# Cross attention's V projection from high and low weights side by side, with V's bias added after the weighing

**Profile.** How to read it: one execution, slowest core, us unless ns; L and a number is a source line. 1 busy time by engine, 2 the same in 40 slices (tenths; PEclk the granted TensorE clock), 3 DMA queues, 4 the chain that set the end, 5 groups by cost and what they waited for, 6 DMA issues and landing times. The chain is left out here.

```text
span 4316.2 us, 141948 instructions
## 1 busy us (share of the span) xinstructions
PE 3770.2 (87%) x63182; PEld 2934.8 (68%) x63182; DVE 2332.2 (54%) x6124; ACT 1780.5 (41%) x3676; POOL 809.0 (19%) x519
## 2 busy tenths in 40 slices
PE   7999998669993999999857899999945699999988
PEld 5877786547772787787535577777724577877865
DVE  4555554465445566666555355555543366665642
ACT  3555553212221454554322355555422244545531
POOL 1111110016771111111220011111021111111100
PEclk9999999679996999999977999999976899999998
DMA  2111110028994112121220111111015512121201
GB/s 85 33 48 41 41 33 13 8 73 295 351 344 155 56 51 71 51 73 35 70 50 21 54 37 48 33 48 41 10 28 187 197 56 69 51 72 49 58 11 34
DMA packets 126575, 332.48 MB, mean 77 GB/s; under 512 B 34896, under 2 KB 72288, under 8 KB 122224
## 3 DMA queue, kind: packets, MB, share of 16 engines
q1 hardware_dynamic: 110272, 285.25, 20.3%
q0 software_dynamic: 12960, 35.41, 2.2%
q10 hardware_dynamic: 2736, 2.75, 0.2%
HBM read 288.00 MB, written 26.96 MB: 73 GB/s over the span
## 5 line engine op out<-in xcount | busy, mean ns | idle before, releaser
L640 DVE CUSTOM_DVE_ANT_0 banks<-banks,x_shade 128x384 f32<-128x384 f32 (+2 forms) x1024 | 558.2, 608 | 496.0 <-PE banks L547 496.0
L644 DVE TENSOR_REDUCE x_pm<-banks 128x4 f32<-128x1536 f32 (+2 forms) x256 | 467.8, 1827 | 470.0 <-PE banks L547 470.0
L768 ACT ACTIVATE x_kT<-banks,x_bk 128x384 f32<-128x384 f32 (+2 forms) x512 | 304.7, 595 | 886.8 <-PE banks L588 886.8
L753 ACT ACTIVATE x_pe<-banks 128x384 f32<-128x384 f32 (+1 forms) x1024 | 474.4, 551 | 207.7 <-PE banks L534 207.7
L487 POOL TENSOR_TENSOR x_cl<-xnT,x_ch 128x1601 fp32r<-128x1601 f32 x60 | 218.0, 3633 | 1701.6 <-ACT x_ch L758 1701.6
L575 PE MATMUL banks<-x_wh,x_ch 128*128 128x256 f32 (+1 forms) x1664 | 522.6, 314 | 11.1 <-ACT x_pl L753 2.4
L753 ACT ACTIVATE x_pl<-banks 128x384 f32<-128x384 f32 x1024 | 419.9, 498 | 162.0 <-PE banks L534 162.0
L534 PE MATMUL banks<-x_q,x_kT 32*128 32x128 f32 x13312 | 473.4, 274 | 1.8 <-issue 1.7
L575 PE MATMUL banks<-x_wh,x_cl 128*128 128x256 f32 (+1 forms) x1664 | 469.3, 282 | 0.5 <-issue 0.4
L575 PE MATMUL banks<-x_wl,x_ch 128*128 128x256 f32 (+1 forms) x1664 | 467.2, 281 | 1.4 <-issue 1.4
L547 PE MATMUL banks<-x_kT,x_q 32*128 32x384 f32 (+2 forms) x4096 | 436.8, 499 | 23.7 <-DVE x_v L678 10.6
(11 more groups left out here) (376 smaller groups left out, 5925.1 us busy)
## 6 DMA issues: line engine op xcount, KB each, us to landing
e_w<-in_L_pack SPq DMA_DIRECT2D x127, 608.0 KB, 5.6
xnT<-in_ctxT SPq DMA_DIRECT2D x64, 800.5 KB, 4.4
x_raw<-in_ctxT SPq DMA_DIRECT2D x60, 800.5 KB, 5.8
e_w<-in_L_pack SPq DMA_DIRECT2D x21, 1154.0 KB, 7.7
x_shade<-mask_rows SPq DMA_DIRECT2D x64, 192.0 KB, 3.4
e_yt<-routed_y SPq DMA_DIRECT2D x8, 1024.0 KB, 6.9
x_shade<-mask_rows SPq DMA_DIRECT2D x32, 256.0 KB, 3.3
a_swap<-a_raw SPq DMA_DIRECT2D x64, 128.0 KB, 2.3
```

The source lines that it names most:

```text
L640: ins = nc.vector.tensor_tensor_reduce(scored_keys, scored_keys, shade[:, lo:hi], 1.0, -3.4e38, ALU.add, ALU.max, pm[:, c, j, g:g + 1])
L644: nc.vector.tensor_reduce(pm[:, c, :, g], net.quads[1 - k % 2][:, :, 0:hi - lo], AX.X, ALU.max).then_inc(max_done, 1)
L753: nc.scalar.activation(probabilities(j, lo, hi).rearrange("p t q -> p (t q)"), sets[k % 2][j][:, 0:(hi - lo) * P], ACT.Exp).then_inc(exp_d ...
L768: nc.scalar.activation(kT[:, c, lo:hi], sets[k % 2][key_bank(k)][:, 0:hi - lo], ACT.Identity, bias=col[:, c:c + 1]).then_inc(k_taken, 1)
```

**Old kernel.**

| | us |
|---|---|
| median of 3 runs | 4323.92 (4323.83 to 4332.31) |
| the profiled execution | 4318.08 |
| its span | 4316.2 |
| PE busy in the span (share) | 3770.2 (87%) |
| PEld, weight loads | 2934.8 (68%) |
| DVE (VectorE) | 2332.2 (54%) |
| ACT (ScalarE) | 1780.5 (41%) |
| PE busy of 50.00 at 400 to 450, in a cross attention | 49.69 |
| DVE, ACT busy in the same stretch | 30.30, 26.37 |

**Task.**

```python
Q = (query @ Wq.T + bq).reshape(B, Lq, H, D)          # B 16, Lq 64, H 16, D 16
K = (key_value @ Wk.T + bk).reshape(B, Lkv, H, D)     # Lkv 1601
V = (key_value @ Wv.T + bv).reshape(B, Lkv, H, D)
scores = jnp.einsum('bqhd,bkhd->bhqk', Q, K) / jnp.sqrt(jnp.float32(D))
scores = jnp.where(mask[:, None, None, :] == 0, -jnp.inf, scores)   # layer 3; layer 1 adds -1e9 * mask
probs = jax.nn.softmax(scores, axis=-1)
context = jnp.einsum('bhqk,bkhd->bqhd', probs, V).reshape(B, Lq, E)
return context @ Wo.T + bo
```

**Patch.** The high and low parts of V's weights lie side by side, chunk by chunk, in one tile. For each tile of keys and each chunk of the contraction one matmul of 512 columns multiplies the high part of the context by both, and one of 256 columns adds the low part of the context times the high weights to the first half; there were three of 256. A tile of V so fills a whole bank, and a job of two tiles takes two banks; K's bank moves up by one there, and the V job waits for the exponentials of all the banks below K's. VectorE adds the two halves with a reduction. V's bias leaves this step: before the division, the bias times the sum of the probabilities is added to the weighed sum, one column per head feature. Two steps are added per item, so the counts of `o_step` go from 6 to 8.

```diff
@@ -357,10 +357,11 @@
             exp_done, k_full, k_taken, v_full, v_taken, pv_full, o_taken, o_step, out_ready):
         shade_in = (shade_in0, shade_in1, shade_in2, shade_in3)
         raw_in, mask_in = (raw_in0, raw_in1), (mask_in0, mask_in1)
-        wh = net.sb(tag + "_wh", [P, 2, KC, D], F32R, ctx=mem)
-        wl = net.sb(tag + "_wl", [P, 2, KC, D], F32R, ctx=mem)
+        wh = net.sb(tag + "_wh", [P, KC, D], F32R, ctx=mem)
+        wl = net.sb(tag + "_wl", [P, KC, D], F32R, ctx=mem)
+        wv_parts = net.sb(tag + "_wv", [P, KC, 2, D], F32R, ctx=mem)
         col = net.sb(tag + "_bk", [P, KC], ctx=mem)
-        bvb = net.sb(tag + "_bv", [P, D], ctx=mem)
+        bv_col = net.sb(tag + "_bv", [P, KC], ctx=mem)
         raw = net.sb(tag + "_raw", [P, CTX], ctx=mem)
         ch = net.sb(tag + "_ch", [P, 2, KC, EVEN], F32R, ctx=mem)
         cl = net.sb(tag + "_cl", [P, 2, KC, EVEN], F32R, ctx=mem)
@@ -427,7 +428,8 @@
             return 1 if weighed(k) else 0
 
         def key_bank(k):
-            return value_bank(k) + valued(k)
+            lo, hi = VALUE_TILES[(k + 4) % CYCLES] if valued(k) else (0, 0)
+            return value_bank(k) + hi - lo
 
         @block.sync
         def _(sp):
@@ -446,7 +448,7 @@
             load_context(0, 0)
             sp.dma_start(raw_v, d[wv].rearrange("(c p) n -> p c n", p=P)).then_inc(wv_in, 16)
             sp.dma_start(col[:], d[bk]).then_inc(bias_in, 16)
-            sp.dma_start(bvb[:], spread(d[bv], (P, D))).then_inc(bias_in, 16)
+            sp.dma_start(bv_col[:], d[bv]).then_inc(bias_in, 16)
             if masked:
                 sp.wait_ge(side_set, 1)
                 load_masks(0, 0)
@@ -564,16 +566,18 @@
 
             def project_v(k):
                 n = k + 4
-                u, bank = n // CYCLES % 2, sets[k % 2][value_bank(k)]
+                u = n // CYCLES % 2
                 if n == 0:
                     pe.wait_ge(wv_low, 1)
                 lo, hi = VALUE_TILES[n % CYCLES]
                 for t in range(lo, hi):
                     w = P if t < KEY_TILES - 1 else LAST_KEYS
+                    bank = sets[k % 2][value_bank(k) + t - lo]
                     for c in range(KC):
-                        for m, (x, y) in enumerate(((ch, wh), (cl, wh), (ch, wl))):
-                            last = nc.tensor.matmul(bank[0:w, (t - lo) * D:(t - lo + 1) * D], x[:, u, c, t * P:t * P + w],
-                                                    y[:, 1, c, :], start=(c == m == 0), stop=(c == KC - 1 and m == 2))
+                        nc.tensor.matmul(bank[0:w], ch[:, u, c, t * P:t * P + w], wv_parts[:, c].rearrange("p x d -> p (x d)"),
+                                         start=(c == 0), stop=False, skip_group_check=True)
+                        last = nc.tensor.matmul(bank[0:w, 0:D], cl[:, u, c, t * P:t * P + w], wv_parts[:, c, 0], start=False,
+                                                stop=(c == KC - 1), skip_group_check=True)
                 last.then_inc(v_full, 1)
 
             def project_k(k):
@@ -585,7 +589,7 @@
                 hi += hi % 2
                 for i in range(KC):
                     for n, (w, x) in enumerate(((wh, ch), (wl, ch), (wh, cl))):
-                        last = nc.tensor.matmul(bank[:, 0:hi - lo], w[:, 0, i, c * P:(c + 1) * P], x[:, u, i, lo:hi],
+                        last = nc.tensor.matmul(bank[:, 0:hi - lo], w[:, i, c * P:(c + 1) * P], x[:, u, i, lo:hi],
                                                 start=(i == n == 0), stop=(i == KC - 1 and n == 2))
                 last.then_inc(k_full, 1)
 
@@ -607,7 +611,7 @@
                         pe.wait_ge(v_taken, min(k + 4, TOTAL))
                     weigh(k)
                 if valued(k):
-                    wait_exp(k, 1 + value_bank(k))
+                    wait_exp(k, key_bank(k))
                     project_v(k)
                 if shifted(k):
                     wait_exp(k, 4)
@@ -661,7 +665,7 @@
                 dve.wait_ge(pv_full, n + 1)
                 if part == 0:
                     if half >= KC:
-                        dve.wait_ge(o_step, 6 * (half // KC))
+                        dve.wait_ge(o_step, 8 * (half // KC))
                     nc.vector.tensor_copy(mine, bank[:, 0:2 * S]).then_inc(o_taken, 1)
                 else:
                     dve.wait_ge(o_taken, n)
@@ -669,15 +673,14 @@
 
             def take_v(k):
                 n = k + 4
-                u, bank = n // CYCLES % 2, sets[k % 2][value_bank(k)]
+                u = n // CYCLES % 2
                 lo, hi = VALUE_TILES[n % CYCLES]
                 dve.wait_ge(v_full, n + 1)
                 for t in range(lo, hi):
                     w = P if t < KEY_TILES - 1 else LAST_KEYS
                     heads = v[0:w, u, t].rearrange("p (h x f) -> p h x f", x=3, f=16)[:, :, 0:3:2]
-                    ins = nc.vector.tensor_tensor(
-                        heads, bank[0:w, (t - lo) * D:(t - lo + 1) * D].rearrange("p (h e f) -> p h e f", e=2, f=16),
-                        bvb[0:w].rearrange("p (h e f) -> p h e f", e=2, f=16), ALU.add)
+                    halves = sets[k % 2][value_bank(k) + t - lo][0:w].rearrange("p (x h e f) -> p h e f x", x=2, e=2, f=16)
+                    ins = nc.vector.tensor_reduce(heads, halves, AX.X, ALU.add)
                 ins.then_inc(v_taken, 1)
 
             def part_sums(b):
@@ -689,17 +692,20 @@
                     dve.wait_ge(out_ready, b)
                 nc.vector.tensor_scalar(num[:], acc[:, :, 0], own, None, ALU.mult).then_inc(o_step, 1)
                 nc.vector.tensor_scalar(sums, acc[:, :, 0], rest, None, ALU.mult).then_inc(o_step, 1)
-                dve.wait_ge(o_step, 6 * b + 1)
+                dve.wait_ge(o_step, 8 * b + 1)
                 nc.vector.scalar_tensor_tensor(num[:], acc[:, :, 1], rest, num[:], ALU.mult, ALU.add).then_inc(o_step, 1)
-                dve.wait_ge(o_step, 6 * b + 2)
+                dve.wait_ge(o_step, 8 * b + 2)
                 nc.vector.scalar_tensor_tensor(sums, acc[:, :, 1], own, sums, ALU.mult, ALU.add).then_inc(o_step, 1)
 
             def divide(b):
-                dve.wait_ge(o_step, 6 * b + 4)
+                dve.wait_ge(o_step, 8 * b + 4)
                 nc.vector.stream_shuffle(rec[:, 0], den[:], [lane ^ 16 for lane in range(32)]).then_inc(o_step, 1)
-                dve.wait_ge(o_step, 6 * b + 5)
+                dve.wait_ge(o_step, 8 * b + 5)
                 nc.vector.reciprocal(rec[:, 1], rec[:, 0]).then_inc(o_step, 1)
-                dve.wait_ge(o_step, 6 * b + 6)
+                for c in range(KC):
+                    nc.vector.scalar_tensor_tensor(num[:, c], rec[:, 0, c * S:(c + 1) * S], bv_col[:, c:c + 1], num[:, c], ALU.mult,
+                                                   ALU.add).then_inc(o_step, 1)
+                dve.wait_ge(o_step, 8 * b + 8)
                 nc.vector.tensor_tensor(net.actT[:, 0:KC, b * S:(b + 1) * S], num[:], rec[:, 1].rearrange("p (c s) -> p c s", c=KC),
                                         ALU.mult).then_inc(out_ready, 1)
 
@@ -733,12 +739,12 @@
             take_q(0)
             take_q(1)
             dve.wait_ge(wk_high, 1)
-            nc.vector.tensor_tensor(wl[:, 0], net.next_w[:], wh[:, 0], ALU.subtract).then_inc(wk_low, 1)
+            nc.vector.tensor_tensor(wl[:], net.next_w[:], wh[:], ALU.subtract).then_inc(wk_low, 1)
             for n, k in enumerate((1, 0)):
                 dve.wait_ge(high_done, n + 1)
                 nc.vector.tensor_tensor(cl[:, 0, k, 0:CTX], staged(0, k), ch[:, 0, k, 0:CTX], ALU.subtract).then_inc(low_done, 1)
             dve.wait_ge(wv_high, 1)
-            nc.vector.tensor_tensor(wl[:, 1], raw_v, wh[:, 1], ALU.subtract).then_inc(wv_low, 1)
+            nc.vector.tensor_tensor(wv_parts[:, :, 1], raw_v, wv_parts[:, :, 0], ALU.subtract).then_inc(wv_low, 1)
             dve.wait_ge(bias_in, 32)
             for k in range(-CYCLES, TOTAL + 2):
                 cycle(k)
@@ -780,11 +786,11 @@
                     take_keys(k)
 
             act.wait_ge(net.next_in, first_in)
-            nc.scalar.activation(wh[:, 0], net.next_w[:], ACT.Copy).then_inc(wk_high, 1)
+            nc.scalar.activation(wh[:], net.next_w[:], ACT.Copy).then_inc(wk_high, 1)
             nc.scalar.activation(ch[:, 0, 1, 0:CTX], staged(0, 1), ACT.Copy).then_inc(high_done, 1)
             split_high(0, 0)
             act.wait_ge(wv_in, 16)
-            nc.scalar.activation(wh[:, 1], raw_v, ACT.Copy).then_inc(wv_high, 1)
+            nc.scalar.activation(wv_parts[:, :, 0], raw_v, ACT.Copy).then_inc(wv_high, 1)
             act.wait_ge(bias_in, 32)
             for k in range(-CYCLES, TOTAL):
                 cycle(k)
@@ -2588,9 +2594,9 @@
         pre = f"L{l}_xattn_"
         for w in ("Wq", "Wk", "Wv", wo):
             o[pre + w] = np.ascontiguousarray(a[pre + w]) if l == 1 else T(a[pre + w])
-        for v in ("bq", "bk"):
+        for v in ("bq", "bk", "bv"):
             o[pre + v] = _columns(a[pre + v], KC)
```

(2 more changed lines are left out.)

**Estimate beforehand.** The prediction took TensorE to be the bound in the four cross attentions. From 4324 us it took 12 for matmuls, added 104 for the wait and took 6 for VectorE waits: 4410 us, between 4375 and 4440.

**After the run.** The edit cost 1.6% of the run time.

The kernel after took 4392.29 us (median of 8 runs, 4389.65 to 4398.28), the kernel before 4324.02 us in the same comparison (4321.91 to 4332.31). The ratio is 1.0156, with a 95% interval from 1.0145 to 1.0167: 68 us slower.

What follows compares the result with a forecast made beforehand.

Steps and rivals of the forecast that it cites:

- the added wait: Odd cycles of the four cross attentions: V also waits for the second exponential, 248 x 0.42 = 104 us more.
- the saving by the matmuls: V projection: a 512- and a 256-column matmul replace three of 256, 0.007 us less, 1,664 times, about 12 us.
- VectorE's cost: V's evacuation: two tiles 1.3 us instead of 0.75, still ending just before the next maxima need the banks.
- a saving of 6 us: Some short waits for VectorE, perhaps 6 us, were to vanish in the delay that the new wait makes.
- a TensorE still draining the maxima: Strongest way to the other side: maxima hide the second exponential's wait, only matmul savings show, 4312 us; faster had chance 0.07.

**Why the prediction was right in its direction and cause, and where its sizes missed.**

The prediction was slower, 4410 us between 4375 and 4440. The kernel took 4392 us. Its cause was the right one. Four of its sizes were off: the added wait was taken too large and the saving by the matmuls too small, each by about 13 us, while VectorE's cost, put at nothing, was about 8 us, and a saving of 6 us did not show. The first two raised the forecast and the last two lowered it, so a part of its closeness is luck.

**What makes the kernel slower.** V for a tile of keys now fills a whole PSUM bank with its high and low halves, so a job of two tiles takes two banks and waits until ScalarE has taken the scores out of both. The Trainium skill, PSUM — Partial Sum Buffer, section The four PSUM rules, says that one matmul's output is at most one bank, 512 fp32 columns; the trace agrees in so far as every V matmul on both weight halves has 512 columns, and none has more. In every odd cycle (every second one, without a weighing) the V job comes straight after the maxima, with nothing to cover the second exponential, and TensorE, which sets the pace there, stands still. With this wait alone put into the kernel before, it took 4408 us, 1.79% more than that kernel beside it. With the changed kernel waiting tile by tile it took 4311 us, 0.44% less than the kernel before, while all else of the change stayed. The weight loads of the V projection waited 167.6 us for exponentials before the change, 258.6 us after it, and 167.1 us with the wait per tile.

**The size of the added wait: predicted 104 us, the trace has 91, the comparisons of times 78 to 92.** The count was right: 248 odd cycles predicted, about 252 waits in the trace. The size of one was not: predicted 0.42 us, in the trace 0.36. The prediction took the spacing of two exponentials, 0.41 us, and assumed that V had been waiting for the first exponential alone. In one odd cycle of two in the unmasked layers the maxima are 512 columns wide, and there TensorE itself was not free earlier. This is such a cycle in the kernel before, and then in the changed one (start us, us, engine line; line 547 or 549 is the maxima, 753 or 759 the exponentials, 575 or 577 V):

```profile
414.48 1.03 PE L547 MATMUL banks<-x_kT,x_q 32*128 32x512 f32 x8
414.72 1.64 ACT L753 ACTIVATE x_pl<-banks 128x384 f32<-128x384 f32 x4 [0.50 <-PE banks L534]
...
415.44 0.38 PE L575 MATMUL banks<-x_wh,x_ch 128*128 128x256 f32 x1
```

```profile
360.53 1.03 PE L549 MATMUL banks<-x_kT,x_q 32*128 32x512 f32 x8
360.77 1.64 ACT L759 ACTIVATE x_pl<-banks 128x384 f32<-128x384 f32 x4 [0.50 <-PE banks L536]
...
361.70 0.50 PE L577 MATMUL banks<-x_wv,x_ch 128*128 128x512 f32 x1
```

From the start of the maxima to V it is 0.96 us before and 1.17 us after. V began 0.72 us after the exponentials, later than the 0.54 us at which the first of them released it in a cycle with 384-column maxima. So 0.18 us of the second exponential was already covered, and only 0.21 us was added. In the cycles with 384-column maxima the same distance went from 0.79 to 1.17 us, 0.38 us more. Such a cycle in the kernel before, and then in the changed one:

```profile
404.69 0.82 PE L547 MATMUL banks<-x_kT,x_q 32*128 32x384 f32 x8
405.48 0.39 PE L575 MATMUL banks<-x_wh,x_ch 128*128 128x256 f32 x1
```

```profile
349.70 0.83 PE L549 MATMUL banks<-x_kT,x_q 32*128 32x384 f32 x8
...
350.87 0.50 PE L577 MATMUL banks<-x_wv,x_ch 128*128 128x512 f32 x1 [0.34 <-ACT x_pe L759]
```

The masked layers have the longest wait where a group of scores is 512 columns wide, as here, before and after:

```profile
1760.31 0.82 PE L547 MATMUL banks<-x_kT,x_q 32*128 32x384 f32 x8
1760.56 2.07 ACT L753 ACTIVATE x_pe<-banks 128x512 f32<-128x512 f32 x4 [1.00 <-PE banks L534]
...
1761.21 0.39 PE L575 MATMUL banks<-x_wh,x_ch 128*128 128x256 f32 x1
```

```profile
1804.77 0.82 PE L549 MATMUL banks<-x_kT,x_q 32*128 32x384 f32 x8
1805.02 2.07 ACT L759 ACTIVATE x_pe<-banks 128x512 f32<-128x512 f32 x4 [1.00 <-PE banks L536]
...
1806.15 0.50 PE L577 MATMUL banks<-x_wv,x_ch 128*128 128x512 f32 x1 [0.57 <-ACT x_pe L759]
```

Here it is 0.90 us before and 1.38 after, 0.48 more. The odd cycles with 384-column scores in the masked layers again have 0.79 and 1.17. The four kinds of odd cycle, 62 of each, give 62 x (0.21 + 0.38 + 0.38 + 0.48) = 90 us, which is the trace's 91. The prediction had named a TensorE still draining the maxima as the strongest way to another outcome; that was thus real, but in a quarter of the odd cycles, and for half of the wait.

**The saving by the matmuls: predicted 12 us, the runs show more.** The spacing was read well: a job of two tiles took 1.50 us instead of 1.53 in the same cycle of layer 0. But the kernel before with only the wait added took 4408 us, and the changed kernel with the plain copy, so with the same waits for exponentials (258.3 and 258.4 us) and an evacuation as cheap as before the change, took 4384 us in the same comparison. The rest of the change thus gives back 24 us before the reduction's cost. About 12 us of them are the spacing; most of what is left shows as idle time with no releaser. These are such times of the weight loads ahead of V and of the weighing (line 575 or 577, line 560 or 562; us, times, longest), in the kernel before with the wait and then in the changed one with the copy:

```profile
PEld banks L575 <- issue: 15.5, 22, 3.1
...
PEld banks L560 <- issue: 14.0, 15, 2.4
```

```profile
PEld banks L577 <- issue: 11.2, 17, 1.5
...
PEld banks L562 <- issue: 6.5, 9, 2.3
```

Together they fell from 29.5 to 17.7 us. In the kernel before they were 34.2 us, in the changed kernel 18.2 and with the wait per tile 16.9. So the fall comes neither with the wait nor with the evacuation; the new matmuls and the moved bias are left as its cause, and no run tells them apart. What these pauses are, the profile does not say.

**VectorE: the price was right, the effect nearly so.** Predicted were 0.6 to 0.7 us for a reduction of 512 elements and, from one cycle of layer 0, no wait of the next maxima for it. It took 686 ns, and the odd cycles of layer 0 are no shorter with a plain copy in its place (4.74 us either way). What the prediction left out was the start of each attention, eight cycles with K, and later also maxima and V, but no scores, where VectorE shows: 4 to 7 us over the four layers, and 8 to 10 us in the times with the cheap copy (4384 us instead of 4392, and 4301 instead of 4311 with the wait per tile). The prediction let 6 us of short waits for VectorE vanish in the delay, and that did not show: the waits for VectorE's maxima ahead of the scores fell, but idle time without a releaser rose at the same place. Ahead of the scores' first weight load in the unmasked layers the waits for VectorE went from 12.5 to 1.0 us, and those without a releaser from 53.6 to 66.1.

**The balance.** Some 90 us of added wait and 8 of evacuation, against some 24 that the rest of the change saves, make 74; the spans differ by 74 and the medians by 68. Only the wait is shown by two experiments from both sides; how the 24 us split is read from traces of kernels whose times differ by a few us from run to run.

**What to carry to other kernels.**

When an operand is widened so that its result takes a second PSUM bank, look at who empties that bank and when: here one more link in the chain that recycles banks cost some 1.8% of the time by itself. Where a job fills several banks, wait for what each tile needs, tile by tile, and not once for the whole job; here that one line turned 1.6% slower into 0.4% faster. To price an added wait, take it from the later of two times, the release and the moment at which the engine itself comes free, and do so for each form of the cycle, since one cycle shown may stand for only half of them.

**What the runs showed of the hardware that was not expected.**

With the granted clock at 1.00 of full speed (the level of 2.4 GHz), a 512-column fp32r matmul with a weight load of its own started 0.23 us after the one before it, and 256-column ones 0.118 us apart, so merging two of 256 into one of 512 columns saves only about 0.01 us. The Trainium skill, TensorE: Matmul & The Clock Gate, section Back-to-back issue gap, gives an isolated matmul a gap of N / 2.4 + 2.5 ns, which makes 0.216 us for 512 columns, and a stream of weight loads and matmuls about 131 ns per matmul at that width; the stream here is slightly above the first figure and well above the second, so here the measured 0.23 us stands.

TensorE's idle time without a releaser ahead of the weighing, taken from the weight loads, fell from 15.4 to 7.3 us when V's projection was changed elsewhere in the cycle, with 1,664 matmuls and their weight loads fewer. No run here tells why.
